# Four-layer gated cross-attention: the end of each attention layer is divided anew between VectorE, GpSimd and ScalarE

## The chip, the cores and the metric

The kernel runs on one core of one Trainium2 chip. The metric is the device time of one launch in microseconds (us). Before the change it is 1061.17 us, the median of three runs (1059.9 to 1061.2).

## What is computed

Four Flamingo layers work on x (4 batches x 512 rows x 128 columns). Each adds a gated cross-attention over a short context (77 keys per batch, 16 heads of 8 columns, in the third layer 16 of 64) and then a gated block of another kind:

```python
x = x + tanh(g_xattn[l]) * xattn_l(layernorm(x), ctx, ctx)   # softmax over 77 keys, 16 heads
x = x + tanh(g_ffn[l])   * ffn_l(layernorm(x))
# ffn_0: 8 experts, the largest gate alone; ffn_1: top 2 of 8 experts
# ffn_2: self-attention over 512 rows, then top 2 of 8 experts; ffn_3: one expert per batch
```

The part that matters here is softmax(scores) @ V in the four attention layers, and the layernorm of the block that follows each of them.

## The kernel before

All is float32 unless said otherwise. Every engine has its own program, written out by hand in one block per engine; semaphores order them. x stays in SBUF as 16 tiles (NT) of 128 rows, four tiles to a batch (TB). The stages are named X0, F0, X1, F1, X2, MLA, MOE, X3, F3.

An attention layer (`cross`) is a skewed loop over the 16 tiles: in one turn the engines work on tiles that lie one to three steps apart. For a tile, TensorE makes the scores (L744 to L755); VectorE takes the row maxima and subtracts them (`largest`, `shift`); ScalarE takes the exponential (`exponent`, L1368); VectorE sums the 1232 columns, 77 for each of 16 heads, into 16 sums (`total`, L2141) and inverts them (`invert`, L2147); GpSimd multiplies the tile's 1232 columns by the 16 inverses (`normalize`, L1794); TensorE transposes the result in ten pieces (`turn_probs`, L772); ScalarE copies these out of PSUM (`evacuate`, L1376 to L1380); TensorE multiplies with the values (`product`, L799); VectorE adds the gated result to x (`update`, L2162).

Each engine takes its steps strictly in order. On VectorE a turn is: row maximum and shift of tile t, sum and inverse of tile t-1, update of tile t-3. On TensorE it is: scores of t, product of t-3, transposes of t-2. A product waits for the update of the tile before it, in X2 for the one before that:

```python
pe.wait_ge(x_new, t.n + XNEW0[s] - (1 if s == X2 else 0))
```

At the end of a layer `early_moments` takes the means and variances (`moments`: L2017, L2020, L2032) of batches 0, 1 and 2, one batch behind each of the updates of tiles 12, 13 and 14. In X0 and X1 the normalised rows of batches 0 and 1 (AHEAD = 2) follow on VectorE, ahead of the last update. The moments of batch 3 are taken whole behind the update of tile 15, then GpSimd takes the roots (`root`, L1768) and VectorE writes the normalised rows (`normed`, L2045) of the batches that are left. TensorE then transposes the rows (L625), ScalarE copies them into FT (`turned_copy`, L1293), and in F0 and F1 TensorE makes the router's logits (`route`, L652), on which VectorE chooses experts (`gate`, from L2198 and L2213).

In F0 ScalarE also writes zeros over the value matrices VW, one batch of 1280 columns behind each of its four copies (L1538); SP waits for these zeros before it issues the 25 transfers that fill VW for X1 (L545). F0's expert loop (`scale0` on ScalarE, L1547; `sum0` on GpSimd, L1832; `add_experts` and `add_scaled` on VectorE, L2493 and L2502) runs over 16 tiles.

Of the kernel before, what the change touches and what calls it, by code (L numbers as in the profile page):

```python
# [17 lines left out]
H, HD = 16, 8  # L18
# [21 lines left out]
TOP1, TOP2, TOP2N = 8, 19, 18  # L40
RANKS = 17
BY_POOL = 5
PLANS = 5
# [166 lines left out]
def build(nc, x_in, packed, w_ffn1, w_moe, w_mla, split2, w_ffn3, rope, mask1, mask3, normed1, sums1, out):  # L210
    ctx = ExitStack()
    with ctx:
# [167 lines left out]
        kv_ps, kv_sb, kv_chain = sem("kv_ps"), sem("kv_sb"), sem("kv_chain")  # L380
        pool_shifted = sem("pool_shifted")
        kbd, vbd, vw_ps, vw_sb, vw_bo = map(sem, ("kbd_done", "vbd_done", "vw_ps", "vw_sb", "vw_bo"))
# [220 lines left out]
        def _(pe):  # L603
# [124 lines left out]
            def cross(s):  # L728
# [30 lines left out]
                def turn_probs(t):  # L759
                    pe.wait_ge(probs, t.n + n0 + 3)  # L760
                    if isinstance(t.n, int) and t.n == 0 and s in FOLD:
                        pe.wait_ge(vw_sb, (FOLD[s] + 1) * B + 1)
# [515 lines left out]
        def _(act):  # L1278
# [58 lines left out]
            def cross(s, scale):  # L1337
# [69 lines left out]
                skewed_loop(act, [(stage, 0), (evacuate, 3), (exponent, 1)], NT, TB)  # L1407

            def gate_exp(n, chain, src, dst):
                act.wait_ge(gate_chain, chain)  # L1410
                go(dst, src, ACT.Exp).then_inc(exp_gate, 1)
# [121 lines left out]
            first_cross()  # L1533

            starts(act, F0)
            for b in range(B):
                turned_copy(F0, b, 0, [(FT[:, cols(b)], None, None)])
                go(VW[:, b, :, :], ident.unsqueeze(1).to_broadcast([P, NC, D]), ACT.Copy, scale=0.0).then_inc(zeros_set, 1)  # L1538
            gate_exp(0, 3, G[:, 1, :, :], G[:, 2, :, :])

            def scale0(t):

                act.wait_ge(e0_ps, t + 1)
                wait(act, e0_pair, t - 1)
                wait(act, e0_half, t - 1)
                for e in range(HALF):
                    m = go(wide[:, t % 2, e, :], ps[:, 6 * (t % 2) + e // 4, e % 4 * D:(e % 4 + 1) * D], ACT.Copy,  # L1547
                           scale=w_all[:, t, e:e + 1])
                m.then_inc(e0_scaled, 1)
            def context1():  # L1550

# [5 lines left out]
            for t in range(NT):  # L1557
                scale0(t)
                if t == 0:
                    context1()  # L1560
                elif t == 1:
                    copy_wT(0)


# [11 lines left out]
            def normed_q1(b):  # L1576
                nth = TURN0[X1] + B + b
                act.wait_ge(offset_set, 2 * b + 4)
                act.wait_ge(turned, nth)
# [18 lines left out]
            second_cross()  # L1598

            starts(act, F1)  # L1600
            for b in range(B):
# [157 lines left out]
        def _(pool):  # L1759
# [17 lines left out]
            def roots(s, k=0):  # L1777
                for b in range(B):
                    root(ROUND0[s] + k * B + b, b)

            def block_values(s, b):

# [5 lines left out]
            def cross(s):  # L1788
                n0 = tiles_before(s)

                def normalize(t):
                    pool.wait_ge(recip, t.n + n0 + 1)
                    p = heads(att[:, 2 + t.slot(2), :])
                    tt(p, p, over_keys(ri[:, t.slot(2), :]), ALU.mult).then_inc(probs, 1)  # L1794

# [5 lines left out]
                if s == X1:  # L1801
                    skewed_loop(pool, [(shift, 0), (normalize, 1)], NT, TB)
                    return
                skewed_loop(pool, [(normalize, 0)], NT, TB)

# [17 lines left out]
            cross(X0)  # L1823
            roots(F0)
            for r in range(KV1):
# [19 lines left out]
            for b in range(B):  # L1845
                root(ROUND0[X1] + 2 * b + 1, b, rounds=2)
                set_offset(b + 1, slice(b * TB, (b + 1) * TB), ROUND0[X1] + 2 * (b + 1))
            cross(X1)
            roots(F1)

# [157 lines left out]
        def _(dve):  # L2008
            v = nc.vector
            tt, ts, stt = v.tensor_tensor, v.tensor_scalar, v.scalar_tensor_tensor  # L2010

            def moments(n, src, b, rms=None, rows=P, of_rows=None):


                counted = n - (B if n >= ROUND0[MLA] + B else 0)
                for i in range(TB):
                    v.bn_stats(stats[0:rows, b * TB + i, :], src(i)).then_inc(s_stats, 1)  # L2017
                dve.wait_ge(s_stats, TB * (counted + 1))
                for i in range(TB):
                    v.bn_aggr(mv[0:rows, b * TB + i, :], stats[0:rows, b * TB + i, :]).then_inc(s_aggr, 1)  # L2020
                dve.wait_ge(s_aggr, TB * (counted + 1))
                at = slice(b * TB, (b + 1) * TB)
# [31 lines left out]
            def moments_of_x(s, first=0):  # L2054
                for b in range(first, B):
                    moments(ROUND0[s] + b, rows_of(x, b), b)

# [3 lines left out]
            def norm_x(s, first=0):  # L2061

                moments_of_x(s, first)
                for b in range(B):
                    if s in (F0, F1):
                        if b >= AHEAD:
                            normed_rows(s, b)
# [29 lines left out]
            def cross(s):  # L2097
# [46 lines left out]
                def invert(t):  # L2144
                    dve.wait_ge(rowsum, t.n + n0 + 1)
                    dve.wait_ge(probs, t.n + n0 + 1)
                    v.reciprocal(ri[:, t.slot(2), :], rs[:, t.slot(2), :]).then_inc(recip, 1)  # L2147

                def early_moments(t):

                    if isinstance(t.n, int) and 0 <= t.n - (NT - TB) < EARLY:
                        b = t.n - (NT - TB)
                        dve.wait_ge(x_new, XNEW0[s] + (b + 1) * TB)
                        moments(ROUND0[s + 1] + b, rows_of(x, b), b)
                        if s in (X0, X1) and b == EARLY - 1:
                            for n in range(AHEAD):
                                normed_rows(s + 1, n)

# [693 lines left out]
```

## Time and profile before

| | |
|---|---|
| median of three runs | 1061.17 us |
| the profiled execution | 1049.98 us, span 1047.8 us |
| TensorE (PE) | 920.8 us busy, 88% |
| VectorE (DVE) | 778.0 us, 74% |
| ScalarE (ACT) | 557.4 us, 53% |
| GpSimd (POOL) | 495.5 us, 47% |
| TensorE's granted clock over the run | 0.932 of full |
| GpSimd's normalisations (L1794) | 163.1 us in 64 instructions |

A row of the timeline gives start, duration, engine, line, operation, output <- input, shapes, count, and in brackets how long the engine was idle before and what released it. PEld is TensorE's weight load. The profile's own slices show a clock of full speed in most of the span and of half speed in a few stretches. A share of busy time over the span says little here, since each stage has another bound; the change touches some 15 us at the end of each attention layer.

### The profile page before, as it was taken

The numbers are of one execution on the slowest core, as the hardware profiler recorded it, in microseconds if no ns is written. First come the engines' busy times: TensorE is split into PE (matmuls) and PEld (weight loads), VectorE is DVE, ScalarE is ACT, GpSimd is POOL, SyncE is SP. The second block draws the span as 40 slices with busy tenths as digits, with TensorE's granted clock in tenths as the row PEclk, the third lists the DMA queues.
The fourth block names the chain that finished last, engine by engine and source line by source line (L and its number), as shares of the span: only waits on it lengthen the run. The fifth ranks groups of instructions, "written<-read, shape, count | busy, mean of one in ns | idle before, by whom it ended". The sixth has DMA issues, their size and how long they took to land.

```text
span 1047.8 us, 19571 instructions
## 1 busy us (share of the span) xinstructions
PE 920.8 (88%) x6337; PEld 658.4 (63%) x6337; DVE 778.0 (74%) x2080; ACT 557.4 (53%) x1494; POOL 495.5 (47%) x467
## 2 busy tenths in 40 slices
PE   6999895898778999779987698988989999989987
PEld 4787633777678999647774243434437677668873
DVE  5989998999767877779995576776734644589982
ACT  3775556896445555624442166666754233445533
POOL 5444554676066664535556667574530600024430
PEclk8999896999789999879999579999999999999998
DMA  9300000000111111500000322221002000000001
GB/s 327 150 1 1 2 6 1 1 1 1 42 39 44 40 47 32 168 1 1 0 1 30 106 59 79 60 85 47 24 18 84 1 1 1 1 2 2 1 1 40
DMA packets 29829, 40.56 MB, mean 39 GB/s; under 512 B 11468, under 2 KB 25036, under 8 KB 29228
## 3 DMA queue, kind: packets, MB, share of 16 engines
q1 hardware_dynamic: 27244, 34.28, 10.4%
q0 software_dynamic: 2496, 5.16, 1.9%
q8 instruction: 48, 0.79, 0.3%
q14 instruction: 41, 0.34, 0.1%
HBM read 31.44 MB, written 7.82 MB: 37 GB/s over the span
## 4 chain that ended last, share of the span: by engine, by line
PE 27%; issue 14%; POOL 8%; DVE 5%; ACT 2%; SPq 1%; DMA 0%; DVEq 0%; POOLq 0%; ACTq 0%
POOL att L1794 6%; PE ps L1169 4%; PE ps L835 4%; PE ps L825 4%; PE ps L1141 4%; PE ps L1153 3%; PE ps L799 1%; PE ps L1255 1%; PE ps L1263 1%; DVE rs L2141 1%; SPq L576 1%; PE ps L1107 1%; DVE stats L2017 0%; DVE U L2045 0%; PE ps L1112 0%
## 5 line engine op out<-in xcount | busy, mean ns | idle before, releaser
L1794 POOL TENSOR_TENSOR att<-att,ri 128x1232 f32<-128x1232 f32 x64 | 163.1, 2549 | 157.8 <-DVE ri L2147 157.8
L799 PE MATMUL ps<-VW,PT 128*128 128x128 f32 (+3 forms) x1280 | 157.6, 278 | 13.1 <-DVE x L2162 11.3
L799 PEld LDWEIGHTS ps<-VW,PT 128*128 128x128 f32 (+1 forms) x1280 | 148.4, 192 | 30.7 <-DVE x L2162 23.7
L1376 ACT ACTIVATE PT<-ps 128x512 f32<-128x512 f32 x128 | 70.5, 594 | 84.2 <-PE ps L772 83.5
L772 PE MATMUL ps<-W,att 128*128 128x128 f32 (+1 forms) x640 | 86.1, 281 | 15.1 <-POOL att L1794 13.6
L1768 POOL TENSOR_TENSOR rstd<-ve,minus_half 128x4 f32<-128x4 f32 x38 | 38.8, 1037 | 116.4 <-DVE ve L2032 99.8
L835 PEld LDWEIGHTS ps<-U,att 128*128 128x128 f32 x512 | 67.2, 194 | 33.7 <-issue 29.6
L2598 DVE CUSTOM_DVE_ANT_0 C<-ps,cmaskb 128x512 bf16<-128x512 f32 (+1 forms) x128 | 71.0, 554 | 19.6 <-PE ps L1141 16.8
L772 PEld LDWEIGHTS ps<-W,att 128*128 128x128 f32 (+1 forms) x640 | 72.0, 142 | 21.2 <-POOL att L1794 14.4
L2141 DVE TENSOR_REDUCE rs<-att 128x16 f32<-128x1232 f32 (+1 forms) x64 | 83.6, 1306 | 1.9 <-ACT att L1362 1.6
L2598 DVE CUSTOM_DVE_ANT_0 U<-ps,cmaskb 128x384 bf16<-128x384 f32 (+1 forms) x128 | 53.9, 421 | 41.6 <-PE ps L1141 41.3
L906 PE MATMUL ps<-PT,att 128*128 128x128 f32 x624 | 80.9, 285 | 4.2 <-issue 2.8
L1141 PE MATMUL ps<-W,U 72*128 72x512 bf16 (+3 forms) x256 | 67.8, 341 | 15.6 <-DMA W<-split 8.9
L906 PEld LDWEIGHTS ps<-PT,att 128*128 128x128 f32 x624 | 76.0, 199 | 7.5 <-issue 4.7
L2294 DVE SCALAR_TENSOR_TENSOR U<-ps,w_all,U 128x128 f32<-128x128 f32 x128 | 36.0, 344 | 59.1 <-PE ps L835 58.9
L1424 ACT ACTIVATE att<-ps 128x512 f32<-128x512 f32 x64 | 38.1, 597 | 76.6 <-PE ps L825 76.5
L1368 ACT ACTIVATE att<-att 128x1232 f32<-128x1232 f32 x48 | 59.2, 1233 | 34.3 <-DVE att L2133 34.3
L1153 PE MATMUL ps<-U,W 108*128 108x512 bf16 (+3 forms) x256 | 71.9, 321 | 5.0 <-ACT VW L1682 2.1
L835 PE MATMUL ps<-U,att 128*128 128x128 f32 x512 | 68.5, 279 | 3.1 <-DVE U L2294 2.4
L825 PE MATMUL ps<-FT,U 128*128 128x512 f32 x128 | 65.9, 602 | 0.0
L1860 POOL DMA_INDIRECT PT<-normed,VBD x39 | 42.2, 1083 | 41.4 <-DVE VBD L2397 29.8
L1450 ACT ACTIVATE FT<-ps,att 128x128 f32<-128x128 f32 x156 | 44.5, 367 | 27.1 <-PE ps L906 26.5
(433 smaller groups left out, 2116.7 us busy)
## 6 DMA issues: line engine op xcount, KB each, us to landing
U<-in_ffn SPq DMA_DIRECT2D x1, 6176.0 KB, 23.0
U<-split SPq DMA_DIRECT2D x144, 32.0 KB
W<-split SPq DMA_DIRECT2D x144, 32.0 KB
W<-in_packed SPq DMA_DIRECT2D x1, 2162.5 KB, 23.9
U<-in_ffn SPq DMA_DIRECT2D x1, 2060.0 KB, 9.6
U<-in_moe SPq DMA_DIRECT2D x1, 2048.0 KB, 7.4
split<-VBD SPq DMA_DIRECT2D x4, 384.0 KB, 2.9
split<-W SPq DMA_DIRECT2D x4, 384.0 KB, 2.8
```

The source lines that it names most:

```text
L772: q = pe.transpose(ps[0:m, (3 if s == X2 else 4) + k, (c % 4) * P:(c % 4 + 1) * P], att[:, 2 + t.slot(2), c * P:c * P + m], ident)
L799: q = mm(attended(s, t), PT[0:m, t.slot(2), c, :], batch(VW, t.group)[0:m, c * D:(c + 1) * D], start=(c == 0), stop=(c == NC - 1))
L825: mm(ps[:, u % 2, :], W1M[:, e, j * P:(j + 1) * P], FT[:, cols(c)], start=True, stop=True)\
L835: t = mm(ps[:, 4 + e % 2, i * D:(i + 1) * D], hh[:, u % 2, i * P:(i + 1) * P], W2M[:, e, j, :], start=(j == 0 and i == 0), stop=(j == J2 - ...
L906: t = mm(ps[:, 2 + 2 * k + a, c * P:(c + 1) * P], chosen1[:, k, at:at + P], pickedT[:, k, :], start=True, stop=True)
L1141: mm(ps[:, 2 * (t % RINGS), 0:(i + 1) * P], queries[0:STACK, n % HOLD, g, i * P:(i + 1) * P], keys[0:STACK, n % HOLD, g, 0:(i + 1) * P], s ...
L1153: mm(ps[:, 2 * (t % RINGS) + 1, 0:S - j * P], keys[0:rows, n % HOLD, g, j * P:(j + 1) * P], queries[0:rows, n % HOLD, g, j * P:S], start=T ...
L1368: go(att[:, 2 + t.slot(2), :], att[:, t.slot(2), :], ACT.Exp, scale=scale).then_inc(expd, 1)
L1376: go(PT[:, t.slot(2), 4 * k:4 * k + 4, :].rearrange("p c n -> p (c n)"), ps[:, k0 + k, :], ACT.Copy).then_inc(probsT, 1)
L1794: tt(p, p, over_keys(ri[:, t.slot(2), :]), ALU.mult).then_inc(probs, 1)
L2141: v.tensor_reduce(rs[:, t.slot(2), 0:n], heads(att[:, 2 + t.slot(2), :])[:, 0:n, :], AX.X, ALU.add)\
L2598: v.tensor_tensor_reduce(unused[t % 2][:, 0:z], ps[:, 2 * (t % RINGS), 0:z], visible[:, S - z:S], -1.0, -NEG, ALU.add, ALU.min, nm[:, n % ...
```

## The change

1. The product with the inverse sums of tiles 14 and 15 is divided: VectorE takes heads 0 to 8 (693 columns) right behind its inverse, GpSimd heads 9 to 15 (539 columns). TensorE waits for both.
2. No moments stand behind the update of tile 12. Those of batches 0 and 1 stand behind the update of tile 13, those of batch 2 and of three tiles of batch 3 behind that of tile 14. Behind the update of tile 15 one tile's statistics are left.
3. In X0 and X1 the normalised rows of batches 0 and 1 are written by ScalarE, behind its last copies of the layer, from a scale and an offset that GpSimd makes between its roots. VectorE waits for these rows before it writes those of batch 2.
4. The zeros of VW move from between ScalarE's copies to behind the scaling of tiles 2 to 5 in F0's expert loop.

```diff
+LAST_TILES, SHARED = 2, 9
 def turn_probs(t):
     pe.wait_ge(probs, t.n + n0 + 3)
+    if isinstance(t.n, int) and t.n >= NT - LAST_TILES:
+        pe.wait_ge(last_probs, LAST_TILES * LAYER[s] + t.n - (NT - LAST_TILES) + 1)
...
+def normed_rows(s, offsets):
+    act.wait_ge(offset_set, offsets)
+    for k in range(AHEAD * TB):
+        go(xn1[:, k, 0:D], x[:, k, :], ACT.Identity, scale=rstd[:, k:k + 1], bias=offset[:, k:k + 1]).then_inc(s_xn, 1)
...
+normed_rows(F0, 4)
 starts(act, F0)
 for b in range(B):
     turned_copy(F0, b, 0, [(FT[:, cols(b)], None, None)])
-    go(VW[:, b, :, :], ident.unsqueeze(1).to_broadcast([P, NC, D]), ACT.Copy, scale=0.0).then_inc(zeros_set, 1)
...
+def clear_values(b):
+    go(VW[:, b, :, :], ident.unsqueeze(1).to_broadcast([P, NC, D]), ACT.Copy, scale=0.0).then_inc(zeros_set, 1)
...
 for t in range(NT):
     scale0(t)
...
+    if 2 <= t < 2 + B:
+        clear_values(t - 2)
...
+normed_rows(F1, 2 * (B + 3))
 starts(act, F1)
...
+def last_tiles_apart(f):
+    skewed_loop(pool, [(f, 0)], NT - TB, TB)
+    for k in range(NT - TB, NT):
+        f(Tile(None, TB, k))
+def roots_and_offsets(s, k):
+    for b in range(B):
+        root(ROUND0[s] + b, b)
+        if b == AHEAD - 1:
+            set_offset(k, slice(0, AHEAD * TB), ROUND0[s] + AHEAD)
...
 def normalize(t):
     pool.wait_ge(recip, t.n + n0 + 1)
-    p = heads(att[:, 2 + t.slot(2), :])
-    tt(p, p, over_keys(ri[:, t.slot(2), :]), ALU.mult).then_inc(probs, 1)
+    first = SHARED if isinstance(t.n, int) and t.n >= NT - LAST_TILES else 0
+    p = heads(att[:, 2 + t.slot(2), :])[:, first:H, :]
+    tt(p, p, over_part(ri[:, t.slot(2), first:H]), ALU.mult).then_inc(probs, 1)
...
+def aggregate(n, src, b, tiles, rows=P):
+    counted = n - (B if n >= ROUND0[MLA] + B else 0)
+    for i in tiles:
+        v.bn_stats(stats[0:rows, b * TB + i, :], src(i)).then_inc(s_stats, 1)
+    dve.wait_ge(s_stats, TB * counted + tiles.stop)
+    for i in tiles:
+        v.bn_aggr(mv[0:rows, b * TB + i, :], stats[0:rows, b * TB + i, :]).then_inc(s_aggr, 1)
+    dve.wait_ge(s_aggr, TB * counted + tiles.stop)
...
 def moments_of_x(s, first=0):
     for b in range(first, B):
-        moments(ROUND0[s] + b, rows_of(x, b), b)
+        moments(ROUND0[s] + b, rows_of(x, b), b, ready=TB - 1 if first else 0)
...
     if s in (F0, F1):
+        if b == AHEAD:
+            dve.wait_ge(s_xn, TB * (ROUND0[s] + AHEAD))
         if b >= AHEAD:
             normed_rows(s, b)
...
 def invert(t):
     v.reciprocal(ri[:, t.slot(2), :], rs[:, t.slot(2), :]).then_inc(recip, 1)
+    if isinstance(t.n, int) and t.n >= NT - LAST_TILES:
+        dve.wait_ge(recip, t.n + n0 + 1)
+        p = heads(att[:, 2 + t.slot(2), :])[:, 0:SHARED, :]
+        tt(p, p, over_part(ri[:, t.slot(2), 0:SHARED]), ALU.mult).then_inc(last_probs, 1)
 def early_moments(t):
-    if isinstance(t.n, int) and 0 <= t.n - (NT - TB) < EARLY:
-        b = t.n - (NT - TB)
+    if not isinstance(t.n, int) or t.n < NT - 3:
+        return
+    for b in {NT - 3: (0, 1), NT - 2: (2,)}.get(t.n, ()):
         dve.wait_ge(x_new, XNEW0[s] + (b + 1) * TB)
         moments(ROUND0[s + 1] + b, rows_of(x, b), b)
-        if s in (X0, X1) and b == EARLY - 1:
-            for n in range(AHEAD):
-                normed_rows(s + 1, n)
+    if t.n == NT - 2:
+        dve.wait_ge(x_new, XNEW0[s] + NT - 1)
+        aggregate(ROUND0[s + 1] + B - 1, rows_of(x, B - 1), B - 1, range(TB - 1))
```

VectorE's order at the end of X0, from the sum of tile 14 on. Before: sum, inverse, update of tile 12, moments of batch 0, then tile 15's sum, inverse, and the update of tile 13.

```order
L2141 TENSOR_REDUCE rs<-att 128x16
L2147 RECIPROCAL ri<-rs 128x16
L2162 SCALAR_TENSOR_TENSOR x<-ps,tg,x 128x128
L2017 BN_STATS stats<-x 128x6 x4
L2020 BN_AGGR mv<-stats 128x2 x4
L2032 TENSOR_SCALAR ve<-mv 128x4
L2141 TENSOR_REDUCE rs<-att 128x16
L2147 RECIPROCAL ri<-rs 128x16
L2162 SCALAR_TENSOR_TENSOR x<-ps,tg,x 128x128
```

Now the same stretch (the change's own line numbers; L2187 is VectorE's share of a normalisation):

```order
L2177 TENSOR_REDUCE rs<-att 128x16
L2183 RECIPROCAL ri<-rs 128x16
L2187 TENSOR_TENSOR att<-att,ri 128x693
L2203 SCALAR_TENSOR_TENSOR x<-ps,tg,x 128x128
L2177 TENSOR_REDUCE rs<-att 128x16
L2183 RECIPROCAL ri<-rs 128x16
L2187 TENSOR_TENSOR att<-att,ri 128x693
L2203 SCALAR_TENSOR_TENSOR x<-ps,tg,x 128x128
L2046 BN_STATS stats<-x 128x6 x4
L2049 BN_AGGR mv<-stats 128x2 x4
L2066 TENSOR_SCALAR ve<-mv 128x4
```

The product of 693 columns stands ahead of each of the two updates, and the moments that stood between the update of tile 12 and the sum of tile 15 are behind the update of tile 13.

ScalarE's order behind the last tile of X0, before: the last copies of the layer (PT), then a copy into FT and a batch of zeros in turn.

```order
L1376 ACTIVATE PT<-ps 128x512 x2
L1379 ACTIVATE PT<-ps 128x128
L1380 ACTIVATE PT<-ps 80x128
L1293 ACTIVATE FT<-ps 128x512
L1538 ACTIVATE VW<-W 128x1280
```

Now:

```order
L1379 ACTIVATE PT<-ps 128x512 x2
L1382 ACTIVATE PT<-ps 128x128
L1383 ACTIVATE PT<-ps 80x128
L1416 ACTIVATE KBD<-x,offset,rstd 128x128 x8
L1296 ACTIVATE FT<-ps 128x512 x4
```

Eight normalised row tiles stand ahead of the four copies, and no zeros between these.

## Rows read from the trace of the kernel before

**Rows 1.** Chain that ended last, end of X3 (start us, us, what)

```profile
1000.72 0.83 issue
...
1003.49 2.50 PE ps L799 x20
```

**Rows 2.** Timeline, end of X0 (columns as told above)

```profile
101.55 0.26 DVE L2162 SCALAR_TENSOR_TENSOR x<-ps,tg,x 128x128 f32<-128x128 f32 x1
...
101.87 2.50 PE L799 MATMUL ps<-VW,PT 128*128 128x128 f32 x20 [1.02 <-DVE x L2162]
...
105.69 2.25 POOL L1794 TENSOR_TENSOR att<-att,ri 128x1232 f32<-128x1232 f32 x1 [1.73 <-DVE ri L2147]
...
105.85 2.50 PE L799 MATMUL ps<-VW,PT 128*128 128x128 f32 x20 [0.39 <-DVE x L2162]
...
109.62 2.47 PE L799 MATMUL ps<-VW,PT 128*128 128x128 f32 x20 [0.18 <-ACT PT L1376]
```

**Rows 3.** Timeline, end of X1

```profile
248.80 2.50 PE L799 MATMUL ps<-VW,PT 128*128 128x128 f32 x20 [1.04 <-DVE x L2162]
...
251.42 0.95 DVE L2141 TENSOR_REDUCE rs<-att 128x10 f32<-128x770 f32 x1 [0.80 <-ACT att L1362]
...
252.89 2.50 PE L799 MATMUL ps<-VW,PT 128*128 128x128 f32 x20 [0.50 <-DVE x L2162]
```

**Rows 4.** Timeline, end of X3

```profile
999.51 2.50 PE L799 MATMUL ps<-VW,PT 128*128 128x128 f32 x20 [1.49 <-DVE x L2162]
```

**Rows 5.** Timeline, end of X2

```profile
543.37 1.40 DVE L2133 TENSOR_TENSOR att<-att,mx 128x1232 f32<-128x1232 f32 x1
543.53 3.34 POOL L1794 TENSOR_TENSOR att<-att,ri 128x1232 f32<-128x1232 f32 x1 [2.42 <-DVE ri L2147]
...
546.93 1.31 PE L772 MATMUL ps<-W,att 128*128 128x128 f32 x10 [1.81 <-POOL att L1794]
...
554.90 0.35 DVE L2162 SCALAR_TENSOR_TENSOR x<-ps,tg,x 128x128 f32<-128x128 f32 x1 [2.23 <-PE ps L799]
```

**Rows 6.** Timeline, first shift of X1, and a later shift

```profile
176.32 0.56 DVE L2130 TENSOR_TENSOR att<-att,mx 128x385 f32<-128x385 f32 x1
176.37 1.20 POOL L1800 TENSOR_TENSOR att<-att,mx 128x385 f32<-128x385 f32 x1 [2.78 <-DVE mx L2123]
...
248.00 0.50 DVE L2130 TENSOR_TENSOR att<-att,mx 128x385 f32<-128x385 f32 x1
```

**Rows 7.** One line's instructions: durations in ns min/median/max, first and last start

```profile
L1800 POOL TENSOR_TENSOR att<-att,mx x16: 826/827/1199, 176.4 to 247.0; 128x385 f32<-128x385 f32 x16
```

**Rows 8.** Timeline, first shift of X2

```profile
452.91 1.89 POOL L1889 CAST W<-U 128x2048 bf16<-128x2048 f32 x1
...
454.07 2.02 DVE L2133 TENSOR_TENSOR att<-att,mx 128x1232 f32<-128x1232 f32 x1
```

**Rows 9.** Timeline, batch 3's moments in F0

```profile
112.52 0.87 DVE L2017 BATCH_NORM_STATS2 stats<-x 128x6 f32<-128x128 f32 x4
...
113.42 0.38 DVE L2020 BATCH_NORM_AGGREGATE mv<-stats 128x2 f32<-128x6 f32 x4
```

**Rows 10.** Timeline, ScalarE: two normalised row tiles in X0

```profile
32.53 0.87 ACT L1478 ACTIVATE xn_s<-x,offset,rstd 128x128 f32<-128x128 f32 x2
```

**Rows 11.** Timeline, F0: zeros, gate's first step, value transfers, one tile's scaling

```profile
113.80 1.26 ACT L1538 ACTIVATE VW<-W 128x1280 f32<-128x1280 f32 x1
...
120.54 0.29 DVE L2198 TENSOR_TENSOR att<-ps,W 128x128 f32<-128x128 f32 x1 [0.29 <-PE ps L652]
...
127.56 21.87 SPq L545 DMA_DIRECT2D VW<-KBD  x25
...
137.52 1.14 ACT L1547 ACTIVATE PT<-ps,w_all 128x128 f32<-128x128 f32 x4 [1.43 <-PE ps L1002]
```

**Rows 12.** Timeline, F1: the gate's first step

```profile
268.56 0.29 DVE L2213 COPY att<-ps 128x128 f32<-128x128 f32 x1 [5.25 <-PE ps L652]
```

**Rows 13.** A stretch of F1: us, busy (x) of each engine, PEclk, DMA share, GB/s

```profile
264.00:266.00 2.00, 2.00 (x11) 2.00 (x12) 0.00 (x0) 0.60 (x1) 0.00 (x0) 0.50 0.00 0
```

More of the change, by code:

```diff
@@ L380, in build @@
         kv_ps, kv_sb, kv_chain = sem("kv_ps"), sem("kv_sb"), sem("kv_chain")
-        pool_shifted = sem("pool_shifted")
+        pool_shifted, last_probs = sem("pool_shifted"), sem("last_probs")
         kbd, vbd, vw_ps, vw_sb, vw_bo = map(sem, ("kbd_done", "vbd_done", "vw_ps", "vw_sb", "vw_bo"))
@@ L1577, in normed_q1 @@
                 nth = TURN0[X1] + B + b
-                act.wait_ge(offset_set, 2 * b + 4)
+                act.wait_ge(offset_set, 2 * b + 6)
                 act.wait_ge(turned, nth)
@@ L1803, in cross @@
                     return
-                skewed_loop(pool, [(normalize, 0)], NT, TB)
+                last_tiles_apart(normalize)
             pool.wait_ge(ld["a"], 16)
@@ L1823, in _ @@
             cross(X0)
-            roots(F0)
+            roots_and_offsets(F0, 1)
             for r in range(KV1):
@@ L1846, in _ @@
                 root(ROUND0[X1] + 2 * b + 1, b, rounds=2)
-                set_offset(b + 1, slice(b * TB, (b + 1) * TB), ROUND0[X1] + 2 * (b + 1))
+                set_offset(b + 2, slice(b * TB, (b + 1) * TB), ROUND0[X1] + 2 * (b + 1))
             cross(X1)
-            roots(F1)
+            roots_and_offsets(F1, B + 2)
             pool.wait_ge(plan_chain, PLANS)
@@ L2010, in _, with moments @@
             tt, ts, stt = v.tensor_tensor, v.tensor_scalar, v.scalar_tensor_tensor
-            def moments(n, src, b, rms=None, rows=P, of_rows=None):
+            def aggregate(n, src, b, tiles, rows=P):
                 counted = n - (B if n >= ROUND0[MLA] + B else 0)
-                for i in range(TB):
+                for i in tiles:
                     v.bn_stats(stats[0:rows, b * TB + i, :], src(i)).then_inc(s_stats, 1)
-                dve.wait_ge(s_stats, TB * (counted + 1))
-                for i in range(TB):
+                dve.wait_ge(s_stats, TB * counted + tiles.stop)
+                for i in tiles:
                     v.bn_aggr(mv[0:rows, b * TB + i, :], stats[0:rows, b * TB + i, :]).then_inc(s_aggr, 1)
-                dve.wait_ge(s_aggr, TB * (counted + 1))
+                dve.wait_ge(s_aggr, TB * counted + tiles.stop)
+            def moments(n, src, b, rms=None, rows=P, of_rows=None, ready=0):
+                aggregate(n, src, b, range(ready, TB), rows)
                 at = slice(b * TB, (b + 1) * TB)
```

## The prediction

> **What bounds the kernel now.** I read four views in this order: the page (TensorE is busy 88% of the span, but an average over stages with other bounds decides nothing here), then the chain that ended last, then the timeline of the four ends of attention layers, then single lines for prices. The change touches only these ends and the heads of the stages behind them.
>
> At the end of X3 the chain shows the order of late things [rows 1]: 0.83 us in which VectorE's small addition behind batch 0's moments does not finish, then the last sum, the last inverse, an update, and from 1003.49 on TensorE's last two products. The reader is to see that the chain leaves VectorE at the update and ends on TensorE, not on GpSimd. The timeline tells the same of X0: the product of tile 13 waits 1.02 us for the update of tile 12 [rows 2], that of tile 14 0.39 us for the update of tile 13, and the last one starts 3.77 us after it (105.85 to 109.62) with 0.18 us of waiting. So 3.77 us is TensorE's own pace for a product and the transposes behind it. X1 and X3 read alike: waits of 1.04 and 0.50 us [rows 3], of 1.49 us [rows 4]. X2 differs. Its product asks for an update one tile earlier, and TensorE waits 1.81 us for GpSimd [rows 5], whose normalisation takes 3.34 us there and 2.25 us in X0.
>
> **The change part by part.** The sum is made against the profiled execution, 1049.98 us (span 1047.8 and 2.2 around it), which lies 11.2 us under the median of 1061.17; I carry the difference over to the median.
>
> *The shared normalisation.* A VectorE product with both inputs in SBUF takes 0.50 us for 385 columns [rows 6] and 1.40 us for 1232 [rows 5]; 693 columns lie between, 0.82 by a straight line. GpSimd's 539 columns lie between 0.83 us for 385 [rows 7] and 2.25 us for 1232 [rows 2]: 1.09. They would start together on the same semaphore, and one place in the trace does that: VectorE at 176.32, GpSimd 0.05 us later [rows 6]. There VectorE took 0.56 instead of 0.50 us, GpSimd 1.20 instead of 0.83 [rows 7], a loss of two thirds of VectorE's time; in X2 it loses 1.1 us under a 1.40 us product [rows 5]. So I take 0.88 us for VectorE (bounds 0.50 and 1.40, nearest the line between them) and 1.09 + 0.7 = 1.8 us for GpSimd (bounds 1.1 and 2.0). A normalised tile is ready about 0.45 us sooner, not 1.2.
>
> *What stands behind it.* On VectorE the share of tile 14 lies ahead of the update of tile 12, with 0.03 us for its own semaphore: 0.91 us later. TensorE waits for exactly this update in X0, X1 and X3 [rows 2, 3, 4], and its products and transposes behind it queue up. In X0 the wait of 0.39 us before the next product falls away, since the moments of batch 0 no longer hold the last sum: products 13 and 14 lie 3.98 us apart today and 3.77 at TensorE's pace, so 0.21 is won back and the last product ends 0.70 later. X3 has the same distance, 999.51 [rows 4] to 1003.49 [rows 1]: 0.70. In X1 the last sum waits for ScalarE, not for the moments [rows 3], and the share of tile 15 stands ahead of the update of tile 13: product 14 again starts 0.91 later, and nothing is won back. The earlier normalised tile buys nothing in these three: TensorE is at its pace.
>
> In X2 GpSimd's share of tile 14 runs under VectorE's share and then under the shift of tile 15: it ends some 0.3 us before today's 546.87. Tile 15's shift and exponential come 0.9 later, the removed moments give that back to the last sum, and the shorter share ends 0.35 before today's. TensorE would end 0.35 sooner. But VectorE now has two batches of moments behind the update of tile 13, 1.5 us each [rows 9], then an update, batch 2's moments and three quarters of batch 3's, 1.0. By that queue the update of tile 15 starts 0.25 us after today's 554.90 [rows 5], bound by VectorE.
>
> *Moments.* Behind the last update three of four statistics and aggregations are gone: three quarters of 0.87 + 0.38 [rows 9], 0.94 us. The rest stays.
>
> *Rows on ScalarE.* Two of them take 0.87 us, a pace of some 0.37 behind the first [rows 10]: eight are 3.1 us, behind ScalarE's last copies, which come as late as the last product. They end 0.4 us after TensorE would want the second batch, so the first copy into FT comes 0.15 later still. VectorE's rows of batch 2 wait for them too. Bounds: 0 (TensorE still busy) and 0.5.
>
> *Zeros.* The four of 1.26 us [rows 11] leave ScalarE's path between copies. In F0 the gate waited only 0.29 us for TensorE [rows 11], and VectorE's own work (batch 3's rows, the context's moments) ends there too, so 0.29 is all that can come of it. In the expert loop they lie behind tiles 2 to 5, where ScalarE stands idle between tiles, 1.43 us ahead of tile 5 [rows 11], enough for one batch: nothing; without that cover, 0.3 us at most per tile. SP's 25 value transfers, 21.87 us from 127.56 [rows 11], wait for the last zeros, behind tile 5 at some 139, and end near 162; their first reader is X1's first product, which stands behind the first shift at 176.32 [rows 6]. Nothing, as long as these 14 us of cover hold. The unrolled GpSimd tiles and the two new waits of TensorE cost nothing that the rows show.
>
> **The sum.** F0: 0.70 - 0.94 + 0.15 for the rows, and the zeros' 0.29 balanced by a router chain that starts 0.85 later and has little slack: 0 (-0.3 to +0.4). F1: VectorE waits 5.25 us for TensorE's router chain [rows 12], so the moments are worth nothing there and the chain starts 0.91 + 0.15 later: +1.1. MLA: 0.25 - 0.94: -0.7. F3: 0.70 - 0.94: -0.25. In all +0.1 us, 1050.1 for the profiled execution and **1061.3 us** for the median: no change. About 0.2%, 2.1 us, is what a measurement of this kernel can tell from none.
>
> **The rivals.**
>
> *The ends are bound by the wait for the normalised tile after all.* For it: GpSimd's waits for VectorE's inverse are the largest in the page, and X2 does wait for it. Against it: rows 2 to 4. Then each layer wins 0.45 of the last tile and 0.94 of moments, and F0 one batch of zeros, 1.26: 4 x 1.4 + 1.3 = 6.9, about 1054.3; half of it, 1057.7. Chance 0.17.
>
> *GpSimd gets ahead of VectorE.* In the first shift of X2 a GpSimd cast had started at 452.91 when VectorE's product came at 454.07: that product took 2.02 us instead of 1.40 [rows 8], as if it stood until the cast's end at 454.80. If GpSimd starts the shared tile first, VectorE stands for its 1.1 us, and update 12 with it: 1.1 more in X0, X1 and X3, 3.3 in all, and 1064.6. It decides at 0.05 us, VectorE's lead in the one place where both start on one semaphore [rows 6]; that row speaks against it. Chance 0.13. The Trainium skill ("SBUF — State Buffer", Who interferes with whom) states it as a rule: a VectorE operation with two SBUF inputs and a GpSimd operation that reads SBUF take a shared port as an exclusive lock for the whole instruction, and the first to start blocks the other. By that rule dividing the tile between these two engines is work in turn, not side by side, and the order of issue decides which of the two cases comes; the 2.02 and the 1.20 us above agree with it, though GpSimd lost somewhat less than VectorE's whole time.
>
> *The router chain slides into slow clock.* In F1 TensorE's granted clock is 0.50 from 264 to 266, the 1.2 GHz level [rows 13], while it turns rows and makes logits; work that is 1.06 us late at full clock costs twice that at half. If F1's chain meets it with its whole delay, +1.1, and F0's with its, +0.8: 1063.2. Chance 0.10. The other way (a stretch that comes later too) is inside the forecast.
>
> **How the numbers follow.** Forecast 0.60, nearly all of it within 0.2% (0.51, with 0.04 faster and 0.05 slower for the errors of a dozen terms). First rival 0.17: 0.13 faster, 0.04 within. Second 0.13: 0.12 slower, 0.01 within. Third 0.10: 0.04 within, 0.06 slower. Faster 0.17, same 0.60, slower 0.23. The range takes in the second rival and half of the error of the forecast below it, 1058.3 to 1064.9; what it leaves out is the first rival at more than half its price.
>
> **What would show it.** VectorE's 693 columns near 0.88 us and GpSimd's 539 near 1.8. The update of tile 12 0.9 us later after its inverse in X0, X1, X3, and TensorE's wait for it grown by as much (1.9, 1.9, 2.4 us). Products 14 and 15 3.77 apart in X0 and X3. No wait of TensorE for GpSimd in these. The last update's moments 0.9 shorter. F1's gate as far behind the product of tile 14 as today's 15.7 us (252.89 to 268.56). I am wrong if VectorE's share takes near 2 us (then slower), or if X0's last product still ends 6.4 us behind the start of GpSimd's last share (105.69 to 109.62 + 2.47 today; I expect 8).

## The result, and the profile after

In paired runs the kernel before took 1059.27 us (median of 19) and the changed one 1063.19 us (median of 19): a ratio of 1.0043, 95% interval 1.003 to 1.0057, so slower by some 4.6 us (the two medians lie 3.9 apart). The forecast was no change, +0.1 us; the time lies inside its range, and the sign was left to the 23% given to slower. The profiled execution took 1062.4 us (span 1060.6); that of before, 1049.98, lies 9 us under its kernel's median, so the 12 us between these two are not the effect. I compare distances inside a stage, from the start of the sum of tile 14's rows.

X0, the timeline of the changed kernel (L2187 is VectorE's share, L1824 GpSimd's, L2203 the update, L802 the product, L2046 the moments' statistics, L2239 F0's gate; start us, us, engine, line, what, and the wait before it), answers to [rows 2, 9, 11]:

```profile
98.83 1.43 DVE L2177 TENSOR_REDUCE rs<-att 128x16 f32<-128x1232 f32 x1
100.58 0.88 DVE L2187 TENSOR_TENSOR att<-att,ri 128x693 f32<-128x693 f32 x1
100.62 1.78 POOL L1824 TENSOR_TENSOR att<-att,ri 128x539 f32<-128x539 f32 x1 [2.43 <-DVE ri L2183]
101.38 0.34 DVE L2203 SCALAR_TENSOR_TENSOR x<-ps,tg,x 128x128 f32<-128x128 f32 x1
101.78 2.50 PE L802 MATMUL ps<-VW,PT 128*128 128x128 f32 x20 [2.02 <-DVE x L2203]
...
105.55 2.47 PE L802 MATMUL ps<-VW,PT 128*128 128x128 f32 x20 [0.18 <-ACT PT L1379]
...
109.30 2.47 PE L802 MATMUL ps<-VW,PT 128*128 128x128 f32 x20 [0.18 <-ACT PT L1379]
...
111.87 0.35 DVE L2203 SCALAR_TENSOR_TENSOR x<-ps,tg,x 128x128 f32<-128x128 f32 x1 [1.14 <-PE ps L802]
112.26 0.29 DVE L2046 BATCH_NORM_STATS2 stats<-x 128x6 f32<-128x128 f32 x1
...
121.20 0.29 DVE L2239 TENSOR_TENSOR att<-ps,W 128x128 f32<-128x128 f32 x1 [1.84 <-PE ps L653]
```

The kernel before, the sum of tile 14 and the update of tile 15:

```profile
99.92 1.42 DVE L2141 TENSOR_REDUCE rs<-att 128x16 f32<-128x1232 f32 x1
...
112.13 0.35 DVE L2162 SCALAR_TENSOR_TENSOR x<-ps,tg,x 128x128 f32<-128x128 f32 x1
```

Up to the last product this is the forecast: 0.88 and 1.78 us, TensorE's wait 2.02 in place of 1.02, products 3.77 and 3.75 apart, one statistic of 0.29 left. But the gate starts 22.37 us behind the sum (121.20 less 98.83); before it was 20.62 (99.92 to 120.54). The update of tile 15 is only 0.83 later (111.87 less 98.83, against 112.13 less 99.92). The rest is TensorE's clock, in the busy times by stretches (PE, PEld, DVE, ACT, POOL, then the granted clock):

```profile
113.00:115.00 2.00, 1.92 (x15) 1.72 (x16) 1.87 (x7) 1.22 (x3) 1.16 (x1) 0.97 0.00 0
115.00:117.00 2.00, 2.00 (x12) 2.00 (x11) 1.93 (x13) 0.60 (x1) 0.17 (x1) 0.50 0.00 0
117.00:119.00 2.00, 2.00 (x11) 2.00 (x11) 1.93 (x12) 0.60 (x1) 1.62 (x2) 0.50 0.01 4
```

It falls to 0.50, the 1.2 GHz level, 16 us behind the sum of tile 14, on the router chain, and stays there to 26. Before, it fell at 19 and stayed to 26 as well:

```profile
117.00:119.00 2.00, 1.32 (x11) 1.08 (x9) 1.86 (x16) 2.00 (x4) 1.01 (x1) 1.00 0.01 4
119.00:121.00 2.00, 2.00 (x9) 1.83 (x10) 1.68 (x8) 1.00 (x1) 1.01 (x1) 0.56 0.00 0
```

X1 and X2, the same view (L2166 and L2169 are the shifts, L1371 the exponential, L1379 a copy into PT, L2254 F1's gate); these answer to [rows 3, 12] and [rows 5]:

```profile
248.38 0.95 DVE L2177 TENSOR_REDUCE rs<-att 128x10 f32<-128x770 f32 x1
...
249.65 0.88 DVE L2187 TENSOR_TENSOR att<-att,ri 128x693 f32<-128x693 f32 x1
249.69 1.78 POOL L1824 TENSOR_TENSOR att<-att,ri 128x539 f32<-128x539 f32 x1 [0.32 <-DVE ri L2183]
250.45 1.44 DVE L2166 TENSOR_TENSOR att<-att,mx 128x385 f32<-128x385 f32 x1
251.81 0.34 DVE L2203 SCALAR_TENSOR_TENSOR x<-ps,tg,x 128x128 f32<-128x128 f32 x1
252.21 4.64 PE L802 MATMUL ps<-VW,PT 128*128 128x128 f32 x20 [2.91 <-DVE x L2203]
...
258.54 2.47 PE L802 MATMUL ps<-VW,PT 128*128 128x128 f32 x20
...
271.29 0.29 DVE L2254 COPY att<-ps 128x128 f32<-128x128 f32 x1 [2.94 <-PE ps L653]
...
556.88 0.88 DVE L2187 TENSOR_TENSOR att<-att,ri 128x693 f32<-128x693 f32 x1
556.92 1.78 POOL L1824 TENSOR_TENSOR att<-att,ri 128x539 f32<-128x539 f32 x1 [2.43 <-DVE ri L2183]
557.67 2.33 DVE L2169 TENSOR_TENSOR att<-att,mx 128x1232 f32<-128x1232 f32 x1
560.03 1.23 ACT L1371 ACTIVATE att<-att 128x1232 f32<-128x1232 f32 x1 [3.33 <-DVE att L2169]
561.17 1.06 ACT L1379 ACTIVATE PT<-ps 128x512 f32<-128x512 f32 x2
561.89 4.10 PE L802 MATMUL ps<-VW,PT 128*128 128x128 f32 x20 [1.82 <-ACT PT L1379]
```

X1 before, the sum of tile 14 and the update of tile 12:

```profile
246.85 0.94 DVE L2141 TENSOR_REDUCE rs<-att 128x10 f32<-128x770 f32 x1
...
248.41 0.34 DVE L2162 SCALAR_TENSOR_TENSOR x<-ps,tg,x 128x128 f32<-128x128 f32 x1
```

The shift of tile 15, which stands behind the share, took 1.44 us in X1 and 2.33 in X2. Before it took 0.50 [rows 6] and 1.40 [rows 5]. GpSimd's share ends at 251.47 and 558.70; the shifts end 0.42 and 1.30 us after that, about their own length: they had stood until GpSimd was done. So the update of tile 12 is 1.87 us later in X1 (251.81 less 248.38, the start of the sum there: 3.43, against 1.56), TensorE stands 2.91 us, and its next product runs at half clock (0.50 from 3 to 10 us behind the sum), 4.64 us for 2.50. In X2 the shift keeps the exponential, and ScalarE's copies of tile 14 queue behind that. In X3 the wait of [rows 4] grew from 1.49 to 2.49:

```profile
1013.23 2.50 PE L802 MATMUL ps<-VW,PT 128*128 128x128 f32 x20 [2.49 <-DVE x L2203]
```

### The profile page after: what moved, and what is told of

Its sections match the earlier page's. It is cut to its first block and busy times, and to the rows that moved or that the text cites. A ratio compares the mean times of both kernels' runs of the same rounds, so it can differ in the third digit from the quotient of the medians.

```text
span 1060.6 us, 19569 instructions
## 1 busy us (share of the span) xinstructions
PE 923.5 (87%) x6333; PEld 660.2 (62%) x6337; DVE 778.3 (73%) x2072; ACT 562.2 (53%) x1510; POOL 492.8 (46%) x471
## 5 line engine op out<-in xcount | busy, mean ns | idle before, releaser
L1824 POOL TENSOR_TENSOR att<-att,ri 128x1232 f32<-128x1232 f32 (+1 forms) x64 | 158.1, 2471 | 157.6 <-DVE ri L2183 157.6
L802 PE MATMUL ps<-VW,PT 128*128 128x128 f32 (+3 forms) x1280 | 161.6, 283 | 17.1 <-DVE x L2203 13.8
L802 PEld LDWEIGHTS ps<-VW,PT 128*128 128x128 f32 (+1 forms) x1280 | 152.4, 196 | 34.9 <-DVE x L2203 25.7
L1379 ACT ACTIVATE PT<-ps 128x512 f32<-128x512 f32 x128 | 70.6, 594 | 88.5 <-PE ps L775 87.7
L1371 ACT ACTIVATE att<-att 128x1232 f32<-128x1232 f32 x48 | 59.2, 1234 | 37.4 <-DVE att L2169 37.4
L1895 POOL DMA_INDIRECT sums<-PT,VBD x39 | 39.1, 1002 | 46.5 <-ACT PT L1467 38.2
```

The source lines that it names most:

```text
L802: q = mm(attended(s, t), PT[0:m, t.slot(2), c, :], batch(VW, t.group)[0:m, c * D:(c + 1) * D], start=(c == 0), stop=(c == NC - 1))
L1371: go(att[:, 2 + t.slot(2), :], att[:, t.slot(2), :], ACT.Exp, scale=scale).then_inc(expd, 1)
L1379: go(PT[:, t.slot(2), 4 * k:4 * k + 4, :].rearrange("p c n -> p (c n)"), ps[:, k0 + k, :], ACT.Copy).then_inc(probsT, 1)
L1824: tt(p, p, over_part(ri[:, t.slot(2), first:H]), ALU.mult).then_inc(probs, 1)
```

## Experiments

My theory: the share costs the time, by standing ahead of the update that TensorE waits for and by leaving VectorE's next product behind GpSimd. Rivals: ScalarE's rows and the moved zeros cost it; or the clock alone. The table gives every timed kernel: its ratio to before, and from its profiled execution (one each) four distances from the start of tile 14's sum, in us: X0's to F0's gate, X1's to F1's gate, X2's to MLA's first turn (TensorE's first transposes there), X3's to the end of the span.

```
                         ratio   95% interval     F0     F1     MLA    end
before                   1                       20.62  21.71  20.30  50.23
the change               1.0043  1.003 -1.0057   22.37  22.91  21.08  50.32
no share                 0.9964  0.994 -0.9988   19.41  21.64  19.38  47.34
share alone              1.0085  1.0061-1.0109   23.19  23.02  21.20  50.40
share behind the update  0.9984  0.9963-1.0005   19.42  21.47  19.08  47.38
share in X0, X3          1.0010  0.9987-1.0033   22.49  22.36  19.37  50.18
share in X1, X2          1.0004  0.9985-1.0023   20.11  22.68  20.84  48.94
moments alone            1.0027  1.0008-1.0045   22.60  23.55  19.37  47.41
no share, zeros back     0.9979  0.9956-1.0003   20.56  19.52  19.37  47.42
delay alone              1.0058  1.0032-1.0084   22.06  23.22  21.51  49.83
first filling            1.0031  1.0006-1.0056   21.29  22.73  20.83  51.22
filling cut to fit       1.0028  1.0004-1.0052   20.45  23.46  20.83  49.84
no share, filling        0.9978  0.9952-1.0003   19.40  21.45  19.36  49.35
```

**Without the share.**

```diff
-LAST_TILES, SHARED = 2, 9
+LAST_TILES, SHARED = 0, 9
```

> The change without its first part: GpSimd normalises every tile whole again; the moments, the rows on ScalarE and the moved zeros stay. Theory (VectorE's share costs the time, by standing ahead of an update and by making the next VectorE product wait for GpSimd): the 4.6 us go, and the earlier moments leave a ratio to before of 0.998 to 1.000; update of tile 15 in X0 12.0 to 12.2 us behind the start of tile 14's sum (12.21 before, 13.04 with the change), in X1 12.3 (16.48 with the change), shift of tile 15 0.50 us in X1 and 1.40 in X2. Rival (rows on ScalarE and zeros in the expert loop cost it): 1.003 to 1.005, with the stretch from F0's gate to X1's first moments 1.2 us longer than before's 39.75 us.

Measured 0.9964 (1055.61 us against 1059.99): faster than both kernels. The updates came at 12.05 and 12.48, the shifts took their old times. The share costs 0.0079, 8.4 us; the four distances differ by 2.96 + 1.27 + 1.70 + 2.98 = 8.9. That these agree so well is partly chance, since one execution's distance to F1's gate is no firm number: five kernels without the share ahead of the update in X1, with the updates there at the same places and the rows on ScalarE, have 21.64, 21.47, 22.36, 19.52 and 21.45, as their stretches at half clock fall differently. The rival of the rows and zeros fell.

**The share alone** on the kernel before (the diff's part on L1824 and L2187, and TensorE's wait).

> The kernel before with the shared normalisation alone; moments, rows and zeros as before. Theory: 1.004 to 1.007, a little worse than the whole change, since the moments' saving is missing; shifts of tile 15 near 1.4 us in X1 and 2.3 in X2. Rival (rows and zeros cost it): 0.999 to 1.001.

Measured 1.0085 in six runs, above the theory's 1.004 to 1.007, though the interval reaches into it: the share costs 9.0 us with the old moments too.

**The share behind the update.**

```diff
-steps + [(last_rope, 0), (update, 3), (early_moments, 3)]
+steps + [(last_rope, 0), (update, 3), (share, 1), (early_moments, 3)]
```

> The whole change, with VectorE's share of tile k issued behind the update of tile k-2 and not ahead of it. Theory: update 12 comes as early as before (TensorE waits about 1.0, 1.0 and 1.5 us for it in X0, X1, X3 and not 2.0, 2.9 and 2.5), GpSimd's share takes 1.1 to 1.3 us, and the ratio falls to 0.999 to 1.002; VectorE's share may stand until GpSimd's ends and then the tile is ready about when it was before, so nothing is gained on before. Rival (the place of the share does not matter, its 0.88 us on VectorE do): 1.003 to 1.005.

Measured 0.9984: nearly all of the price is gone with the same work on the same engines. X1 in its timeline (L2190 is the share here):

```profile
244.21 0.50 DVE L2166 TENSOR_TENSOR att<-att,mx 128x385 f32<-128x385 f32 x1
244.37 1.27 POOL L1824 TENSOR_TENSOR att<-att,ri 128x539 f32<-128x539 f32 x1 [0.32 <-DVE ri L2183]
244.62 0.34 DVE L2206 SCALAR_TENSOR_TENSOR x<-ps,tg,x 128x128 f32<-128x128 f32 x1
244.88 1.50 DVE L2190 TENSOR_TENSOR att<-att,ri 128x693 f32<-128x693 f32 x1
```

Now the shift is first and takes 0.50; it is the share that stands until GpSimd ends at 245.64, and 1.50 us of it harm nobody.

**Sharing in two layers**, X0 and X3, or X1 and X2:

```diff
+SHARING = [0, 3]
...
-if isinstance(t.n, int) and t.n >= NT - LAST_TILES:
+if isinstance(t.n, int) and t.n >= NT - LAST_TILES and LAYER[s] in SHARING:
```

> The whole change, with tiles shared in X0 and X3 only, whose next VectorE product reads its scores from PSUM and was not held up (X1 and X2 normalise on GpSimd as before). If the held-up shift of tile 15 in X1 and X2 is the larger half of the price: 1.001 to 1.003. If the update that stands behind the share is all of it: 1.003 to 1.0045, as X0 and X3 keep their 0.83 us.

> The complement of sharing in X0 and X3: tiles shared in X1 and X2 only, where the next VectorE product takes both inputs from SBUF. The stage distances read so far (X1's gate 22.9 against 21.6 without, MLA's first steps 0.8 late, X0's gate 19.4 and F3's end 47.3 as without the share) give 0.998 to 1.001; if the two pairs of layers add up to the whole change (1.0043 less 0.9964, of which X0 and X3 took 0.0046): 0.999 to 1.001.

Measured 1.001 and 1.0004: 0.0046 and 0.0040 above no share, 0.0086 together, about the whole price (0.0079). The first alone would have named the held-up shift as the larger half, but the second shows that the two pairs pay about the same, within intervals of 0.002 either way: neither pair is all. What X1 and X2 pay holds the delay and the held shift together. One part missed: with sharing in X1 and X2 only, X0 and F3 should have been as without the share (19.4 and 47.3), and were 20.11 and 48.94. X0's updates stood at the same distances, but the clock fell at 16 us there and for 7 us: where it falls is not fixed by the program alone.

**Delay without sharing**: VectorE sums a constant in the share's place.

```diff
-LAST_TILES, SHARED = 2, 9
+LAST_TILES, SHARED = 0, 9
...
 v.reciprocal(ri[:, t.slot(2), :], rs[:, t.slot(2), :]).then_inc(recip, 1)
+if isinstance(t.n, int) and t.n >= NT - 2:
+    dve.wait_ge(recip, t.n + n0 + 1)
+    v.tensor_reduce(junk[:, :], w("ident")[:, 0:115].unsqueeze(1).to_broadcast([P, 6, 115]), AX.X, ALU.add)
```

> No shared tiles; in their place VectorE sums 690 numbers of a constant per partition (one input, read by nobody else, some 0.87 us by the 0.94 us of a sum over 770 columns) behind the inverses of tiles 14 and 15: the delay of the share without GpSimd's part of it. If the delay of the update ahead of TensorE is the price: X0's gate 22.3 and F3's end 50.2 behind the sum of tile 14, as with the share, with the long stretches at 0.50 back, and a ratio of 1.001 to 1.004; in X1 and X2 the shift of tile 15 stays at 0.50 and 1.40 us and the update of tile 12 comes at 2.45 and 5.05 us, not at 3.43 and 6.01. If the shared access of GpSimd and VectorE is the price: 0.996 to 0.999.

Measured 1.0058: VectorE's delay without any sharing costs as much. In X0 and X3, where no shift was held, it costs 2.65 and 2.49 us against no share (22.06 and 49.83), nearly the share's 2.96 and 2.98. But the part on X1 and X2 was wrong, so there this kernel does not have the delay alone. Its timeline there (the constant's sum is L2187, the shifts L2167 and L2170):

```profile
250.09 0.87 DVE L2187 TENSOR_REDUCE junk<-W 128x6 f32<-128x690 f32 x1
250.14 2.25 POOL L1825 TENSOR_TENSOR att<-att,ri 128x1232 f32<-128x1232 f32 x1 [0.32 <-DVE ri L2184]
250.88 1.92 DVE L2167 TENSOR_TENSOR att<-att,mx 128x385 f32<-128x385 f32 x1
...
554.85 0.87 DVE L2187 TENSOR_REDUCE junk<-W 128x6 f32<-128x690 f32 x1
554.89 2.25 POOL L1825 TENSOR_TENSOR att<-att,ri 128x1232 f32<-128x1232 f32 x1 [2.42 <-DVE ri L2184]
555.64 2.80 DVE L2170 TENSOR_TENSOR att<-att,mx 128x1232 f32<-128x1232 f32 x1
```

The shift took 1.92 and 2.80 us though nothing was shared. With nothing between, it starts 0.16 us ahead of GpSimd (244.21 and 244.37 above) and runs in its own 0.50; held back until GpSimd has started, by the share or by the sum of a constant, it stands to GpSimd's end. The Trainium skill ("SBUF — State Buffer", Who interferes with whom) says just that: of a VectorE operation with two SBUF inputs and a GpSimd operation that reads SBUF, the first to start has the ports for the whole instruction, whatever the operations' shapes. The rows here agree: the sum of a constant has one input and ran beside GpSimd in 0.87 us, while GpSimd took the 2.25 us that it takes alone [rows 2]; the shifts ended 0.41 and 1.30 us after GpSimd. Only leads of 0.01 to 0.02 us can't be read so: with the share behind the update, GpSimd's product starts that much ahead in X0, yet VectorE's took 0.87 us and GpSimd's 1.83.

**Filling TensorE's wait** before the product of tile 13, in the changed kernel: 14, 20 and 17 matmuls in X0, X1, X3, then 8, 12 and 10.

```diff
+FILL = {X0: 14, X1: 20, X3: 17}
...
+if isinstance(t.n, int) and t.n == NT - 3 and s in FILL:
+    pe.wait_ge(*((scores_read, LAYER[s] * NT + 1) if s == X1 else (shifted, NT + n0 + 1)))
+    for _ in range(FILL[s]):
+        mm(ps[:, 0, 0:D], ident, ident, start=True, stop=True)
 pe.wait_ge(x_new, t.n + XNEW0[s] - (1 if s == X2 else 0))
```

> The whole change, with 14, 20 and 17 matmuls of the identity (into a bank that nobody reads any more) put on TensorE ahead of the product of tile 13 in X0, X1 and X3, about as long as most of its wait for the update of tile 12 (2.0, 2.9 and 2.5 us); nothing else is moved, and the update still comes 0.9 us late. If it is TensorE's standing still that brings the early and long stretches of granted clock 0.50 (from 16 to 25 us behind the start of tile 14's sum in X0 with the change, 19 to 22 without the share; from 22 to 29 in X3 with it, none without): those shrink or go, X0's gate falls from 22.4 us to 20.4 to 21.0, F3's end from 50.3 to 48 to 49, and the ratio to before is 0.998 to 1.001. If it is the lateness by itself: gate near 22.4, end near 50.3, ratio 1.003 to 1.005.

The first filling measured 1.0031 and was too long: a matmul of it took 0.235 us, where 14 in a wait of 2.0 leave 0.14 each, and it delayed the product by 0.94 us in X0. So its ratio decides nothing. Even so X0's gate came 1.08 earlier than with the change. So once more, cut:

> The filling once more, cut to 8, 12 and 10 matmuls (0.235 us each, as the first filling showed), so that it ends before the late update of tile 12 and delays nothing. If TensorE's standing still there brings the early stretch at 0.50: products as with the change (6.72 and 10.47 in X0), X0's gate 20.3 to 21.3 and not 22.4, X1 without the stretch from 13 to 19 us, ratio 0.998 to 1.002. F3's stretch stays if lateness makes it (end 50.2), and goes if the standstill does (48.3).

Measured 1.0028: outside the 0.998 to 1.002 that I expected, and not separated from the change's 1.0043. X0 in its timeline (L801 the filling, L807 the product, L2244 the gate) and its stretches:

```profile
100.22 1.95 PE L801 MATMUL ps<-W 128*128 128x128 f32 x16
102.41 2.50 PE L807 MATMUL ps<-VW,PT 128*128 128x128 f32 x20 [0.23 <-DVE x L2208]
106.18 2.47 PE L807 MATMUL ps<-VW,PT 128*128 128x128 f32 x20 [0.18 <-ACT PT L1384]
109.93 2.47 PE L807 MATMUL ps<-VW,PT 128*128 128x128 f32 x20 [0.18 <-ACT PT L1384]
119.91 0.28 DVE L2244 TENSOR_TENSOR att<-ps,W 128x128 f32<-128x128 f32 x1
```

```profile
115.00:117.00 2.00, 2.00 (x20) 2.00 (x20) 1.97 (x11) 0.60 (x2) 0.00 (x0) 1.00 0.00 0
117.00:119.00 2.00, 1.91 (x18) 1.82 (x16) 1.90 (x15) 0.60 (x1) 1.16 (x2) 1.00 0.01 4
```

The products stand where the change has them (6.72 and 10.47 behind the sum, which starts at 99.46 here), the router chain runs at full clock, and the gate comes at 20.45, not 22.37. So between these single executions 1.92 us of the share's 2.96 in X0 are the clock on the router chain, and 1.04 the delay. That TensorE's wait of 2.02 us brings the early fall is supported, not shown. The three executions with the share ahead of the update in X0 (the change, the share alone, the share in X0 and X3) have a stretch of some 10 us at 0.50 from 16; the two with that wait filled have one of 3.4 us from 20; of the five with early moments, the update on time and the rows on ScalarE, three have 3.4 us from 19, one 7 us from 19, one the 7 us from 16 named above. But delay alone, with the same wait (2.01), has 3.4 us from 3 and then 7 us from 20, and moments alone, where that wait is 1.02 and one of 1.57 stands ahead of the router, has 10 us from 16. So the wait alone does not settle where the clock falls.

Over all executions the granted clock points the same way. Its mean over the span is 0.9298 with the change (19 executions), 0.9353 without the share and 0.9339 with the filling cut to fit (12 each), with standard errors of 0.0006, 0.0015 and 0.0013. The two pairs of layers differ by it too: 0.9305 with the share in X0 and X3, 0.9353 with it in X1 and X2 (12 each). So the price in X0 and X3 goes with a lower clock; that in X1 and X2 shows none.

In X1 the stretch at 0.50 named above went too (it stood from 3 to 10 us behind the sum; the expectation's 13 to 19 is wrong), and the update of tile 15 came at 13.93, not 16.48. But another stretch then covers the router, and the gate is no earlier: this part of the expectation held and won nothing. F3 gained 0.48, between the two cases.

**The parts behind the share.** Moments alone (rows of batches 0 and 1 on VectorE again, zeros in F0's copies), and moments and rows with the zeros back:

```diff
+if s in (X0, X1):
+    for n in range(AHEAD):
+        normed_rows(s + 1, n)
...
-normed_rows(F0, 4)
...
-normed_rows(F1, 2 * (B + 3))
```

```diff
 turned_copy(F0, b, 0, [(FT[:, cols(b)], None, None)])
+go(VW[:, b, :, :], ident.unsqueeze(1).to_broadcast([P, NC, D]), ACT.Copy, scale=0.0).then_inc(zeros_set, 1)
...
-if 2 <= t < 2 + B:
-    clear_values(t - 2)
```

> The kernel before with the moments of the last batches moved behind the last sums, and nothing else: no shared tile, rows of batches 0 and 1 on VectorE, zeros in F0's copies. By the prediction's price (0.94 us behind the last update of each layer, of which F1 gives nothing): 0.997 to 0.999. But VectorE then has 2.5 us of moments and 2.1 us of rows between the updates of tiles 14 and 15, 3.75 us apart, so X0 and X1 may win nothing while X3, which has no rows there, wins up to 2.9 us (50.2 to 47.3 behind the sum of tile 14): 0.997 to 0.999 again, with X0's gate at 20.0 to 21.0 and not 19.4.

> Moments and rows on ScalarE without the shared tiles, zeros back in F0's copies. If the zeros' move is worth what the prediction gave it (at most 0.29 us): 0.996 to 0.997, the same as without the shared tiles alone (0.9964). If the zeros on the way of F0's copies hold the gate: X0's gate 1 us or more later than 19.4, ratio 0.997 to 0.999. If zeros in the expert loop cost more than they save: 0.994 to 0.996.

Moments alone measured 1.0027, slower than before and outside what I expected. VectorE's rows are why (X0, its timeline; L2072 the rows, L2197 the update of tile 15):

```profile
110.81 2.14 DVE L2072 TENSOR_SCALAR KBD<-x,mv,rstd 128x128 f32<-128x128 f32 x8
112.87 0.34 DVE L2197 SCALAR_TENSOR_TENSOR x<-ps,tg,x 128x128 f32<-128x128 f32 x1
```

The update comes 13.06 us behind the sum (it starts at 99.81), not 12.05, and the gate at 22.60; of this, too, a part is the clock, at 0.50 from 16. With nothing else changed but the rows on ScalarE: 0.9979, and 20.56. So the earlier moments pay in F0 only because the rows left VectorE. The zeros' move brings the gate from 20.56 to 19.41 in the profiles; their ratios, 0.9979 and 0.9964, don't separate. ScalarE's line with the zeros back (L1548 a zero, L1296 a copy) shows the place:

```profile
114.60 0.59 ACT L1296 ACTIVATE FT<-ps 128x512 f32<-128x512 f32 x1
115.08 1.27 ACT L1548 ACTIVATE VW<-W 128x1280 f32<-128x1280 f32 x1
116.24 0.60 ACT L1296 ACTIVATE FT<-ps 128x512 f32<-128x512 f32 x1
...
117.88 0.60 ACT L1296 ACTIVATE FT<-ps 128x512 f32<-128x512 f32 x1
```

A copy each 1.64 us: ScalarE was the pace of the router chain there.

**No share, with filling** (6, 6 and 10 matmuls).

> No shared tiles, and 6, 6 and 10 matmuls of the identity ahead of the product of tile 13 in X0, X1 and X3, within its waits of 1.0, 1.0 and 1.5 us. If a shorter standstill of TensorE keeps its clock up: the stretches at 0.50 in X0 (19 to 22 us) and X1 (17 to 26 us) shrink, ratio 0.992 to 0.996. If not: 0.996 to 0.998, as without the filling.

Measured 0.9978: no gain, so here a shorter standstill did not keep the clock up. X0's stretch at 0.50 stayed (19 to 22 us), and in X3 the filling held the product up by 0.58 us and F3 fell into 0.50 again.

## Why the prediction was right in its time and wrong in its parts

The time came inside the range, but not by the sum as it stands: the share was under-priced by 5.8 us, the rest by 1.3, and these errors have opposite signs. That the time still lies inside the range is in part luck.

**Durations and places: right in X0 and X3.** VectorE 0.88, GpSimd 1.78, TensorE's waits 2.02 and 2.49 (1.9 and 2.4 forecast), products at their own 3.77; X0's last product ends 8.2 us behind GpSimd's last share (8 forecast). The first rival was rightly set aside: nothing gains from a tile that is normalised sooner.

**"Tile 15's shift and exponential come 0.9 later"** (X2) and the 0.91 of X1: failed. They come later and last longer, 0.93 and 0.94 us more, and X1's wait for the update came to 2.91 us, not 1.9. I had the rule, and the 2.02 us row of [rows 8], but looked only at the two shares that start together; the product that stands next on VectorE now finds GpSimd running. The second rival's mechanism came, in a place it did not name. MLA's head was to be 0.7 us earlier and is 0.78 later: the moments gave their 0.93 (20.30 before, 19.36 to 19.38 in every run with neither the share nor the delay in X2), the share took 1.70 and not 0.25.

**"F0: 0 (-0.3 to +0.4)":** failed, +1.75. The delay was about as forecast (0.83 for 0.70); what I left to a rival of 0.10 is that the half clock takes in the router chain. The filling puts it at 1.92 us in one execution. That the third rival's 1063.2 is the measured median is luck: it had F1's chain pay as much.

**"F1: +1.1":** +1.20, for other reasons: the update of tile 15 was 4.15 us later, and the chain behind it ran at full clock where before it ran at 0.50 [rows 13]. So the sign that I gave, a gate 15.7 us behind the product of tile 14, failed: it is 12.75 (258.54 to 271.29). And since F1's distance moves by 2.8 us in the five kernels that are listed under "Without the share", with the stretches at half clock, the 1.20 says little by itself.

**"F3: -0.25":** +0.09, and the span is given to 0.1 us only. Delay and moments are as priced, +1.00 and -0.94 on VectorE's normalised rows (14.25 before, 14.31 with the change, 13.31 without the share). What no term had: with the early moments and X3's update on time, F3 escapes the long stretch at 0.50 in all six executions and, up to its last microsecond, any stretch in four; with the update late, and in the kernel before, it has one. Its first four matmuls of 512 columns, with the change and without the share:

```profile
1035.62 3.78 PE L1258 MATMUL ps<-FT,att 128*128 128x512 f32 x4 [1.29 <-DVE att L2740]
```

```profile
1032.30 1.98 PE L1258 MATMUL ps<-FT,att 128*128 128x512 f32 x4 [1.84 <-DVE att L2740]
```

From 50.23 to 47.34 the moments won 2.9 us, for a forecast of 0.94. Why one microsecond decides this the filling did not settle: F3 kept a shorter, later stretch at 0.50.

**The sum.** By my terms the share cost 2.6 us and the rest won 2.5. Measured, it cost 8.4 and the rest won 3.8 (interval 1.3 to 6.4). The four distances make +3.8 of the 4.6 us. The zeros I gave 0.29 at most look like 1.15, in one profile each. The stretch from F0's gate to X1's sum of tile 14, which holds F0's expert loop, is 0.9 us longer with the change (127.18 against 126.31). That goes with the clock as well: the four executions above 127 (the change, sharing in X0 and X3, zeros back, delay alone: 127.2 to 127.5) have 3.4 us more at 0.50 inside it, behind the stretch that covers the gate, and the nine others lie between 126.0 and 126.3. Why these four have it stays open.

## What to carry to other kernels

When work is divided between VectorE and GpSimd, price the next VectorE instruction with two SBUF inputs too: the question is which engine has started when it comes, and 0.16 us of lead decides between 0.50 and 1.44 us. Put a helper's share behind the instruction that another engine waits for, not ahead of it: the same work cost 8.4 us ahead of the update, and some 2 behind it (0.9984 less 0.9964; their intervals overlap). And a delay of TensorE is to be priced with the clock of the chain behind it, which can't be read from the program alone: in single executions 1.04 us of delay became 2.96 in X0, and 1.00 became 2.98 in F3.

## What was not expected of the hardware

A VectorE sum over one input ran beside GpSimd in its 0.87 us, while the shift behind it stood for 1.5: the block is by operand, seen in one timeline. And where TensorE stood 2.02 us in place of 1.02, its granted clock fell 16 us behind the sum of tile 14 in three executions and stayed at 0.50 for some 10 us, where it mostly fell at 19 for 3.4 us without the share; with 1.95 us of the same wait filled it fell at 20. Two executions do not fit (delay alone, moments alone), and a filling of the shorter wait, without the share, changed nothing in X0.
